# Gathers of gate values spread from one tile per step to one tile in four steps, and the layer norm's last instruction moved later in VectorE's order

## The chip, the cores and the metric

The kernel runs on one core of one Trainium2 chip. The metric is device time in microseconds (us), the median of several executions. Five engines work side by side, each with its own list of instructions, and they meet only through semaphores: TensorE (PE: matmuls, and PEld: its weight loads), VectorE (DVE), ScalarE (ACT), GpSimd (POOL) and SyncE (SP, which here only starts transfers). The profile also gives the clock that TensorE was granted, as a share of its full speed.

## The reference, cut to what matters

2048 users each have a history of 200 items with 128 numbers per item, a mask, an age in hours and a popularity. For each user:

```python
maskf = hist_mask.astype(dt)
decay = jnp.exp(-alpha * hist_age_hours) * maskf
mean_hist = (hist_items * maskf[..., None]).sum(1) / (maskf.sum(1, keepdims=True) + 1e-06)
q = mean_hist @ Wq.T
scores = jnp.einsum('bd,btd->bt', q, hist_items @ Wk.T) * scale + jnp.log(decay + 1e-12)   # masked items: -inf
long_term = softmax(scores) @ (hist_items @ Wv.T)
# the last (up to) 5 of the first cnt items, cnt = number of masked-in items
short_term = (hist_items * lk[..., None]).sum(1) / denom
mean_pop, mean_rec = (hist_popularity * lk).sum(1) / denom, (hist_age_hours * lk).sum(1) / denom
g = jax.nn.sigmoid(stack([mean_pop, mean_rec]) @ gate_w.T + gate_b)
user = g * short_term + (1.0 - g) * long_term
out = (user - mu) / jnp.sqrt(var + 1e-05) * ln_gamma + ln_beta
```

The gate g needs only five popularities and five ages of each user. They lie at a place in memory that depends on the user's mask, so they are fetched by an indirect transfer, a gather.

## The kernel before, in words

Sizes. A **group** is 32 users (two chunks, c = 0 and 1, of 16 users), whose history is one buffer of x with 128 partitions, 2 chunks, 25 columns j and 128 numbers; 64 groups are worked off in 64 **steps**, and six x buffers turn over. Four groups make a **tile** of 128 users; the 16 tiles are the unit of the gate, the short term, the layer norm and the store. The **place** of a step is its number modulo 4. The texts below call a step by its number i and by its place.

What a step does, by engine. Scores are dot products of each item with the user's query. Of the 25 columns, VectorE takes 13 of chunk 0 and 12 of chunk 1, one instruction each (`score`, L767, each with a short read of the accumulator). The rest, 12 and 13 columns, is multiplied by GpSimd, one instruction for a chunk (`multiply`, L363), and summed by ScalarE, an activation and an accumulator read per column (`sum_products`, L444). There is one `products` buffer for each chunk. So GpSimd may write a chunk of group i only when ScalarE has summed that chunk of group i-1 (the semaphore scored_a), and ScalarE may start on it only when GpSimd has finished.

ScalarE's order in step i is: the columns of chunk 1 of group i-1, broken up by `copy_attended` (every second step), by `inverse_deviation` of the layer norm (place 0, L499 and L501), by `copy_attended_t` (place 3) and by `copy_sums` (L478); then the columns of chunk 0 of group i, with `copy_mean` (L485), `copy_query` (L493), the softmax's `exponentials` (L456), `store` (place 0, L505: a wait for result_ready and then a transfer started from ScalarE's own queue) and `exp_gate` between them.

GpSimd's order in step i is: multiply chunk 0; the gathers; multiply chunk 1. The gathers are those of gate values (`fetch_gate_values`, L375: one of popularities and one of ages for a tile, each an indirect transfer) and, at place 3, that of the tile's windows of five items (`fetch_windows`, L387). Before the loop GpSimd fetches the gate values of tiles 0 and 1; in the loop those of tile i + 2 in step i, so steps 0 to 13 have one pair of gathers each, and the later ones none.

VectorE's order in step i puts its 25 score columns in a row, and between them the small work of the group before: `add_logs` (L791; it waits for scored_a of both chunks of group i-1), the maxima and the shift, then `build_attention_weights` (L826) at the end. At place 1 the short term is summed, at place 3 the long term is added, the statistics taken and the value centred, and at place 0 of the next four steps `normalise` (L1023) forms the result. It waits for ScalarE's `inverse_deviation`. It stands after 9 of the 25 columns, before `add_logs`, which stands after 13.

Gates. `GATE_BATCHES` lists (first tile, end tile, step). In that step VectorE forms the gate logits of those tiles (L932 to L949), ScalarE takes an exponential in the next step, and there VectorE forms the gate values (`gate_values`, L956 to L975). Both are chains of tiny instructions, each waiting for the one before. There are three batches, at steps 2, 12 and 28. Who needs them: `weigh_denominators` (place 2) and `short_term` (place 1) of their tiles.

TensorE's order in step i is: the masked sums of group i+1, `project_values` (place 3, waits for `copy_attended_t`), the attention sums of group i-2 in three parts, with the turning of the sums (L600, waits for `copy_sums`) and the queries (L611) between them.

Of the kernel before, what the change touches and what calls it, by code (L numbers as in the profile page):

```python
# [46 lines left out]
FIRST_TILES = 2  # L47
FIRST_GROUPS = 4

GATE_BATCHES = [(0, 4, 2), (4, 8, 12), (8, 16, 28)]  # L50


def batch_of(tile):
# [42 lines left out]
def build(nc, items, mask, age, popularity, Wq, Wk, Wv, gate_w, gate_b, ln_gamma, ln_beta, decay_alpha, out):  # L96
# [24 lines left out]
    with ctx:  # L121
# [201 lines left out]
        def _(pool):  # L323
# [47 lines left out]
            def fetch_gate_values(k):  # L371

                pool.wait_ge(row_idx_ready, 1)
                for values, source in ((pop_win, pop_rows), (age_win, age_rows)):
                    nc.gpsimd.indirect_dma_start(  # L375
                        out=values[:, k.const, :], out_offset=None, in_=source[:, :],
                        in_offset=bass.IndirectOffsetOnAxis(ap=row_idx[:, k.const:k.const + 1], axis=1))\
                        .then_inc(win_loaded[batch_of(k.const)], 16)
# [13 lines left out]
            def step(i):  # L392
                if i.inside(0, GROUPS):
                    multiply(i, 0)
                if (i + FIRST_TILES).inside(FIRST_TILES, TILES):
                    fetch_gate_values(i + FIRST_TILES)
                if i.const % GROUPS_PER_TILE == 3 and i.inside(0, GROUPS):
                    fetch_windows((i - 3).per(GROUPS_PER_TILE))
                if i.inside(0, GROUPS):
                    multiply(i, 1)  # L400
# [315 lines left out]
        def _(dve):  # L716
# [300 lines left out]
            def normalise(k):  # L1017

                dve.wait_ge(rstd_ready, k.times(1, 1))
                dve.wait_ge(centred, k.times(1, 1))  # L1020
                if k.due(16):
                    dve.wait_ge(stored, k.times(16))
                nc.vector.scalar_tensor_tensor(out=result[:, :], in0=user, scalar=rstd, in1=beta[:, :],  # L1023
                                               op0=ALU.mult, op1=ALU.add).then_inc(result_ready, 1)
# [12 lines left out]
            def step(i):  # L1037
# [26 lines left out]
                if behind and d.const % 2 == 0:  # L1064
                    copy_logs(d)
                upto(9)
                if closing:
                    normalise(kc)
                upto(13)
                if i.const == 0:  # L1070
                    copy_turned_logs(2)
# [20 lines left out]
                for w in range(WINDOW):  # L1092
                    if short:
                        short_term(ks, w)
                    if finish:
                        close(kf, w)
                    upto(20 + w)
                for n, (_, _, begin) in enumerate(GATE_BATCHES):
                    if i.const == begin:
# [45 lines left out]
```

## Time and profile before

| what | value |
| --- | --- |
| three runs, median (range) | 656.18 us (652.55 to 658.65) |
| the profiled execution, its own time | 655.42 us |
| its span, first to last instruction | 653.7 us |
| busy: DVE, ACT, PE, POOL | 90%, 88%, 84%, 79% |
| mean granted TensorE clock | 0.942 |
| steps 0 to 63 begin (chunk 0's multiply on GpSimd) | 32.1 us to 626.4 us |

The profiled execution lies 0.76 us under the median of the runs. No single engine is busy all the time; four of them are at 79 to 90%. The start of a step is read here as the start of GpSimd's multiply of chunk 0 (L363, 128x1536), that of a tile as the start of its place 0.

### The profile page before, as it was taken

The page shows a single profiled execution, that of the slowest core. Times are in us where ns is not written, and L with a number is a line of the kernel's source. Part 1 is how long each engine was busy: PE and PEld are TensorE (multiplying, and loading weights), DVE is VectorE, ACT ScalarE, POOL GpSimd, SP SyncE. Part 2 cuts the span into 40 slices and gives each one's busy share as a digit, 9 for nine tenths or more (in the row PEclk, how much of TensorE's full clock was granted, in tenths as well). Part 3 has the DMA queues.
Part 4 walks back from the last instruction along what each step waited for, and adds up shares of the span by engine and source line. Part 5 has one row for each costly group of instructions (what it writes and reads, how often), then busy time and mean ns, then how long its engine had stood idle before and what let it go on. Part 6 is the DMA issues. An engine that isn't in the chain of part 4 may idle for free.

```text
span 653.7 us, 24808 instructions
## 1 busy us (share of the span) xinstructions
PE 549.0 (84%) x7744; PEld 364.7 (56%) x7744; DVE 586.6 (90%) x4291; ACT 574.7 (88%) x3544; POOL 516.7 (79%) x198
## 2 busy tenths in 40 slices
PE   0668898887899888898898888898998888898975
PEld 0434565555666565655566565655666565665653
DVE  4889799698999989998999989999999989999983
ACT  4169798897999999999989999999999999999992
POOL 3499989899787868887778878778888878778870
PEclk9979799798998989989999989899899989899878
DMA  8999799798899989999989999999999999999100
GB/s 300 412 408 366 294 342 342 282 376 321 331 357 357 389 329 388 372 381 373 379 316 393 382 339 386 357 385 371 343 379 392 382 340 383 355 388 371 73 22 8
DMA packets 42034, 220.07 MB, mean 337 GB/s; under 512 B 5168, under 2 KB 7856, under 8 KB 41776
## 3 DMA queue, kind: packets, MB, share of 16 engines
q1 hardware_dynamic: 36144, 211.80, 83.7%
q0 software_dynamic: 2304, 5.33, 2.3%
q10 hardware_dynamic: 3456, 1.38, 0.8%
q8 instruction: 61, 1.00, 0.6%
q14 instruction: 69, 0.57, 0.2%
HBM read 217.44 MB, written 1.05 MB: 334 GB/s over the span
## 4 chain that ended last, share of the span: by engine, by line
ACT 47%; PE 22%; POOL 14%; DVE 7%; issue 7%; DMA 2%; POOLq 1%; ACTq 0%; DVEq 0%
ACT products L444 39%; POOL products L363 10%; PE attn_ps L575 9%; PE sums_ps L575 4%; PE query_ps L611 3%; DVE unused_v L767 2%; POOL pop_win L375 2%; ACT attended L463 2%; PE turn_ps L600 2%; PE turn_ps L663 2%; POOL age_win L375 2%; DMA products<-in_L_rec_Wv_dram 2%; ACT sums_sb L478 2%; ACT mean_t L485 1%; ACT query_sb L493 1%
## 5 line engine op out<-in xcount | busy, mean ns | idle before, releaser
L363 POOL TENSOR_TENSOR products<-x,query_sb 128x1536 f32<-128x1536 f32 (+1 forms) x128 | 461.5, 3609 | 89.2 <-ACT products L444 88.2
L444 ACT ACTIVATE products<-products 128x128 f32<-128x128 f32 x1600 | 470.8, 303 | 14.3 <-POOL products L363 14.1
L767 DVE CUSTOM_DVE_ANT_0 unused_v<-x,query_ps 128x128 bf16<-128x128 f32 x1600 | 382.3, 283 | 1.5 <-ACT query_sb L493 1.5
L444 ACT ACTIVATION_READ_ACCUMULATOR products<-products 128x1 f32 x1600 | 312.6, 195 | 0.0
L575 PE MATMUL attn_ps<-x,attn_w 128*32 128x256 f32 (+1 forms) x3328 | 242.8, 403 | 7.9 <-DVE attn_w L826 7.9
L575 PE MATMUL sums_ps<-x,mask_w 128*32 128x256 f32 (+1 forms) x3328 | 201.3, 379 | 0.0
L575 PEld LDWEIGHTS sums_ps<-x,mask_w 128*32 128x32 f32 (+1 forms) x3328 | 137.7, 111 | 47.4 <-issue 5.9
L575 PEld LDWEIGHTS attn_ps<-x,attn_w 128*32 128x32 f32 (+1 forms) x3328 | 106.6, 114 | 79.6 <-issue 20.4
L767 DVE DVE_READ_ACCUMULATOR2_ANT raw<- 128x1 f32 x1600 | 137.9, 86 | 0.0
L600 PE MATMUL turn_ps<-pick,sums_sb 128*128 128x32 f32 x256 | 41.7, 287 | 51.6 <-ACT sums_sb L478 51.6
L600 PEld LDWEIGHTS turn_ps<-pick,sums_sb 128*128 128x128 f32 x256 | 34.6, 196 | 79.5 <-ACT sums_sb L478 73.3
L826 DVE TENSOR_TENSOR attn_w<-exps,vector_ps 128x800 f32<-128x800 f32 x64 | 63.1, 987 | 5.5 <-ACT exps L456 5.4
L753 DVE SCALAR_TENSOR_TENSOR mask_w<-logs_p,vector_ps 128x800 f32<-128x800 f32 x60 | 59.1, 985 | 0.0
L611 PEld LDWEIGHTS query_ps<-qk,mean_t 128*128 128x128 f32 x256 | 37.9, 213 | 36.7 <-ACT mean_t L485 28.1
L611 PE MATMUL query_ps<-qk,mean_t 128*128 128x128 f32 x256 | 51.5, 330 | 6.7 <-ACT mean_t L485 4.3
L478 ACT ACTIVATE sums_sb<-sums_ps,scales 128x256 f32<-128x256 f32 x64 | 29.8, 466 | 25.8 <-PE sums_ps L575 25.8
L791 DVE CUSTOM_DVE_ANT_0 raw<-raw,vector_ps 128x25 f32<-128x25 f32 x128 | 18.1, 180 | 23.9 <-ACT products L444 23.0
L663 PE MATMUL turn_ps<-pick,attended 128*128 128x32 f32 x256 | 35.1, 281 | 0.7 <-ACT attended L463 0.7
L375 POOL DMA_INDIRECT pop_win<-n_r_hist_popularity_dram,row_idx x16 | 19.1, 1194 | 18.0 <-DVE row_idx L900 15.6
L493 ACT ACTIVATE query_sb<-query_ps 128x256 f32<-128x256 f32 x64 | 24.3, 379 | 9.6 <-PE query_ps L611 9.5
L663 PEld LDWEIGHTS turn_ps<-pick,attended 128*128 128x128 f32 x256 | 31.6, 194 | 1.4 <-ACT attended L463 0.9
L485 ACT ACTIVATE mean_t<-turn_ps 128x256 f32<-128x256 f32 x64 | 23.8, 372 | 5.4 <-PE turn_ps L600 5.3
(113 smaller groups left out, 347.0 us busy)
## 6 DMA issues: line engine op xcount, KB each, us to landing
x<-in_r_hist_items_dram SPq DMA_DIRECT2D x64, 1664.0 KB, 7.8
x<-in_r_hist_items_dram SPq DMA_DIRECT2D x64, 1536.0 KB, 11.4
x<-in_r_hist_age_hours_dram SPq DMA_DIRECT2D x1, 1600.0 KB, 9.2
out_dram<-result ACTq DMA_DIRECT2D x16, 64.0 KB, 3.4
attn_w<-in_r_hist_mask_dram SPq DMA_DIRECT2D x1, 400.0 KB, 4.7
pop_win<-n_r_hist_popularity_dram,row_idx POOLq DMA_INDIRECT x16, 5.2
age_win<-in_r_hist_age_hours_dram,row_idx POOLq DMA_INDIRECT x16, 5.3
window<-in_r_hist_items_dram,row_idx POOLq DMA_INDIRECT x16, 6.8
```

What stands on the lines that cost most here:

```text
L363: nc.gpsimd.tensor_tensor(products[c][:, :, :], x[g.const % X_SLOTS][:, c, SV[c]:J, :], query_sb[g.const % 2][:, c:c + 1, :].to_broadcast( ...
L375: nc.gpsimd.indirect_dma_start(out=values[:, k.const, :], out_offset=None, in_=source[:, :], in_offset=bass.IndirectOffsetOnAxis(ap=row_id ...
L444: ins = nc.scalar.activation(products[c][:, j, :], products[c][:, j, :], ACT.Copy, accum_out=raw[g.const % 2][:, c, SV[c] + j:SV[c] + j + 1])
L478: nc.scalar.activation(sums_sb[:, :, :].rearrange("p s d -> p (s d)"), sums_ps[:, 0:2 * D], ACT.Copy, scale=scales[:, g.const:g.const + 1] ...
L493: nc.scalar.activation(query_sb[g.const % 2][:, :, :].rearrange("p c d -> p (c d)"), query_ps[g.const % 2][:, 0:CHUNKS * D], ACT.Copy).the ...
L575: ins = nc.tensor.matmul(out[at:at + USERS_PER_CHUNK * size, 0:D * size], weights[:, c, j:j + size, :].rearrange("p j b -> p (j b)"), x[g. ...
L600: mm = pe.matmul(mean_t_ps, sums_sb[:, s, :], pick[:, s, :, :].rearrange("p c b -> p (c b)"), start=(s == 0), stop=(s == 1))
L611: mm = pe.matmul(query_ps[g.const % 2][:, D * c:D * (c + 1)], users.rearrange("p b t -> p (b t)"), qk[:, :], start=True, stop=True)
L663: mm = pe.matmul(attended_t_ps[:, at:at + GROUP], attended[:, g.const % 2, s, :], pick[:, s, :, :].rearrange("p c b -> p (c b)"), start=(s ...
L753: nc.vector.scalar_tensor_tensor(out=mask_w[g.const % 2][:, :, :, :].rearrange("p c j b -> p (c j) b"), in0=marks.rearrange("p c (j b) -> ...
L767: ins = nc.vector.tensor_tensor_reduce(unused_v[:, UNUSED_BLOCK * (block % UNUSED_BLOCKS) + at, :], x[g.const % X_SLOTS][:, c, j, :], quer ...
L826: nc.vector.tensor_tensor(attn_w[:, g.const % 2, :].rearrange("p (j b) -> p j b", b=USERS_PER_CHUNK), exps[:, :, :].rearrange("p c (j b) - ...
```

## The change: what it does

Three things. The gate values of tiles 2 and 3 are still gathered in steps 0 and 1, one pair each, but those of tiles 4 to 15 now come one pair per tile at place 2, in steps 2, 6, 10, ... 46. The number of gathers is the same. The gates come in four batches of four tiles, at steps 2, 18, 34 and 50, where there were three, at 2, 12 and 28, the last of eight tiles. And `normalise` stands after 21 columns of a step at place 0, inside the loop over w, where it stood after 9; `add_logs`, the maxima and the shift now come before it.

```diff
-GATE_BATCHES = [(0, 4, 2), (4, 8, 12), (8, 16, 28)]
+GATE_BATCHES = [(0, 4, 2), (4, 8, 18), (8, 12, 34), (12, 16, 50)]
...
                 if i.inside(0, GROUPS):
                     multiply(i, 0)
-                if (i + FIRST_TILES).inside(FIRST_TILES, TILES):
+                if i.inside(0, 4 - FIRST_TILES):
                     fetch_gate_values(i + FIRST_TILES)
+                if i.const % GROUPS_PER_TILE == 2 and i.per(GROUPS_PER_TILE).inside(0, TILES - 4):
+                    fetch_gate_values(i.per(GROUPS_PER_TILE) + 4)
                 if i.const % GROUPS_PER_TILE == 3 and i.inside(0, GROUPS):
                     fetch_windows((i - 3).per(GROUPS_PER_TILE))
...
                 upto(9)
-                if closing:
-                    normalise(kc)
                 upto(13)
...
                     if finish:
                         close(kf, w)
+                    if closing and w == 2:
+                        normalise(kc)
                     upto(20 + w)
```

## Rows read from the trace of the kernel before

**Rows 1.** Waits of the whole span: waiter, whom it waited for: us in total, times, longest.
```profile
POOL products L363 <- ACT products L444: 88.2, 90, 2.4
...
DVE result L1023 <- ACT u L501: 15.0, 14, 2.8
ACT products L444 <- POOL products L363: 14.1, 11, 2.9
```

**Rows 2.** Timeline of GpSimd in step 10: start, duration, what; idle before in brackets.
```profile
137.03 0.99 POOL L375 DMA_INDIRECT pop_win<-n_r_hist_popularity_dram,row_idx  x1 [0.16 <-issue]
...
139.28 7.19 POOL L363 TENSOR_TENSOR products<-x,query_sb 128x1664 f32<-128x1664 f32 x2
```

**Rows 3.** Timeline of GpSimd in steps 50 and 51 (places 2 and 3).
```profile
506.44 3.46 POOL L363 TENSOR_TENSOR products<-x,query_sb 128x1536 f32<-128x1536 f32 x1 [0.49 <-ACT products L444]
511.01 3.75 POOL L363 TENSOR_TENSOR products<-x,query_sb 128x1664 f32<-128x1664 f32 x1 [1.11 <-ACT products L444]
...
518.88 0.99 POOL L387 DMA_INDIRECT window<-in_r_hist_items_dram,row_idx  x1 [0.16 <-issue]
```

**Rows 4.** Timeline of ScalarE: its first column of chunk 1 of group 50.
```profile
514.98 0.33 ACT L444 ACTIVATE products<-products 128x128 f32<-128x128 f32 x1
```

**Rows 5.** Windows: stretch, length, busy PE, PEld, DVE, ACT, POOL, clock, DMA, GB/s.
```profile
60.91:193.19 132.28, 111.90 (x1548) 73.87 (x1546) 116.11 (x876) 115.36 (x719) 118.55 (x53) 0.91 0.88 334
```

**Rows 6.** Windows: step 51 (place 3), then tiles 12 and 14.
```profile
515.26:524.45 9.19, 8.73 (x144) 5.76 (x140) 9.19 (x68) 8.71 (x57) 8.22 (x3) 1.00 0.96 384
...
488.86:524.45 35.59, 31.91 (x489) 21.61 (x484) 34.62 (x263) 35.08 (x223) 29.87 (x9) 1.00 0.99 381
561.36:598.52 37.16, 33.40 (x489) 22.41 (x484) 34.76 (x263) 35.38 (x223) 29.89 (x10) 0.95 0.95 366
```

**Rows 7.** Windows of the eleven tiles 4 to 14: the row of their sum.
```profile
sum 405.33, PE 362.65 PEld 243.60 DVE 385.05 ACT 388.36 POOL 328.55; mean PE 32.97 PEld 22.15 DVE 35.00 ACT 35.31 POOL 29.87
```

**Rows 8.** Windows: steps 28 to 30 with a gate batch, and 48 to 50.
```profile
303.93:332.84 28.91, 23.98 (x369) 16.42 (x364) 27.93 (x212) 26.91 (x169) 21.64 (x6) 1.00 0.94 354
488.86:515.26 26.40, 23.19 (x352) 15.85 (x346) 25.43 (x196) 26.37 (x168) 21.66 (x7) 1.00 1.00 380
```

**Rows 9.** Windows of VectorE: gate logits of step 28, gate values of step 29.
```profile
311.94:313.84 1.90, 1.66 (x11) 1.00 0.95 236
323.15:324.70 1.55, 1.34 (x11) 1.00 1.01 412
```

**Rows 10.** Timeline of VectorE in step 48: normalise, add_logs, the 22nd column, the attention weights.
```profile
492.58 0.35 DVE L1023 SCALAR_TENSOR_TENSOR result<-vector_ps,u,beta 128x128 f32<-128x128 f32 x1 [0.74 <-ACT u L501]
...
493.81 0.18 DVE L791 CUSTOM_DVE_ANT_0 raw<-raw,vector_ps 128x25 f32<-128x25 f32 x1
...
496.24 0.28 DVE L767 CUSTOM_DVE_ANT_0 unused_v<-x,query_ps 128x128 bf16<-128x128 f32 x1
...
497.11 0.99 DVE L826 TENSOR_TENSOR attn_w<-exps,vector_ps 128x800 f32<-128x800 f32 x1
```

**Rows 11.** Timeline of ScalarE in step 48 around the store.
```profile
493.59 0.19 ACT L444 ACTIVATION_READ_ACCUMULATOR products<-products 128x1 f32 x1
...
495.80 0.34 ACTq L505 DMA_DIRECT2D out_dram<-result  x1
...
...
496.98 0.30 ACT L444 ACTIVATE products<-products 128x128 f32<-128x128 f32 x1
```

**Rows 12.** Timeline of TensorE: the projection of step 7 and that of step 51.
```profile
105.27 0.49 PE L673 MATMUL max_ps<-wv_t,attended_t 128*128 128x128 f32 x2 [1.67 <-ACT attended_t L470]
...
518.26 0.49 PE L673 MATMUL max_ps<-wv_t,attended_t 128*128 128x128 f32 x2 [0.46 <-ACT attended_t L470]
```

**Rows 13.** Windows: the 7.5 us behind that projection of step 7.
```profile
105.27:112.76 7.49, 7.49 (x120) 5.48 (x124) 6.28 (x44) 5.58 (x34) 6.71 (x6) 1.00 0.89 311
```

**Rows 14.** Timelines: VectorE's longest instruction at the start, GpSimd's first gather beside it.
```profile
23.81 3.48 DVE L909 SCALAR_TENSOR_TENSOR x<-attn_w,x 128x3200 f32<-128x3200 uint8 x1
...
23.98 4.34 POOL L375 DMA_INDIRECT pop_win<-n_r_hist_popularity_dram,row_idx  x1 [15.57 <-DVE row_idx L900]
```

## Prediction

> **What bounds the kernel now.** I read the table of waits first. The two largest entries of the loop are one handover seen from both sides: GpSimd waited 88.2 us for ScalarE to free a products buffer, ScalarE 14.1 us for products [rows 1]. So in most steps ScalarE has enough work queued and GpSimd stands idle, and in a few it is the other way round. The timelines of GpSimd say which. In step 10 a pair of gathers stands between the two multiplies: from the end of the first multiply (0.16 us before 137.03) to the second at 139.28 it takes 2.41 us, and the second multiply and the next step's first follow each other without a gap [rows 2]. GpSimd is never idle there: it sets the pace. In step 50, without gathers, it waits 1.11 us before chunk 1 and 0.49 us before chunk 0 [rows 3]: ScalarE sets the pace. The windows give the sizes: steps 3 to 15 last 132.28 us, or 10.18 us each [rows 5]; the eleven tiles behind them sum to 405.33 us, or 36.85 us a tile and 9.21 us a step [rows 7].
>
> A tile is not always the same. Tile 12 takes 35.59 us at a granted clock of 1.00, tile 14 takes 37.16 us at 0.95 [rows 6]. In the same answer 8 of the eleven tiles show 0.95 and 3 show 1.00: once in most tiles the clock falls from 2.4 to 1.2 GHz for a short stretch after TensorE has been idle, and ScalarE then waits for late sums. A fall costs 37.16 - 35.59 = 1.57 us.
>
> **The gathers that leave steps 3 to 13.** Of the 14 pairs of the loop, those of steps 0, 1, 2, 6 and 10 stay where they are. Nine leave steps 3 to 13 and arrive at steps 14, 18, ... 46. So I price steps 3 to 15 anew, as one clean step 3 (9.19 us [rows 6]) with 0.3 us that step 2's pair still leaves to it, and three tiles of 36.85 us plus the stall of one pair, S. With S = 1.08 (next part) that is 9.5 + 3 x 37.93 = 123.3 us against 132.28 [rows 5]: **-9.0 us**. Bounds: with three tiles as clean as tile 12 it is -12.8; with three as slow as tile 14 and S = 1.3, it is -7.4.
>
> **What a pair costs at place 2.** In step 50 chunk 1's multiply starts at 511.01, just when ScalarE frees the buffer, 1.11 us after chunk 0's multiply has ended. A pair in between makes that 2.41 [rows 2, 3], so it starts 1.30 us later. It ended at 514.76, and ScalarE began to sum it at 514.98 [rows 3, 4]: a slack of 0.22 us. S = 1.30 - 0.22 = 1.08 us, in which ScalarE stands still. Who else waits: GpSimd's next multiply, which had 0.49 us of idle time and now starts 0.8 us later; behind it the window gather and chunk 1 of step 51, which stay ahead of a ScalarE that is 1.08 us late. The delay comes before `copy_attended_t` and `copy_sums` in ScalarE's list, so TensorE and VectorE, which wait for these, move with it, and nothing later in the tile takes it back: in the clean tile ScalarE is busy 35.08 of 35.59 us [rows 6]. The eight pairs of steps 18 to 46 fall in tiles 4 to 11, which had none: 8 x 1.08 = **+8.6 us**. Ends: 0, if idle time that I don't see covers it, and 8 x 1.30 = 10.4. I take 8.6: of the 13 steps at place 2 without gathers, for which this one stands here, 11 have a slack of 0.22 to 0.36 us.
>
> A gather's own price could be another. The first one lasted 4.34 us where the later ones take 0.94 to 0.99, and it began 0.17 us after a VectorE instruction of 3.48 us [rows 14]; it ended about 1 us after that. The Trainium skill (SBUF - State Buffer, "SBUF: two separate sides") says that GpSimd and a VectorE instruction in a two-port mode or with two SBUF inputs exclude each other for the whole instruction; by that rule a pair put beside such an instruction would wait it out. What VectorE runs while the new pair would be issued in step 50 are score columns, as it was in step 10, so I add nothing; a pair that did meet one would cost up to 3.4 us more.
>
> **The gates.** Logits take VectorE 1.90 us and values 1.55 us [rows 9], nearly the same for four tiles as for eight, since they are chains of tiny instructions. One batch is added. The old batch of steps 28 and 29 made steps 28 to 30 last 28.91 us against 26.40 in clean steps [rows 8]: 2.5 us of price for 3.45 us of work. The new ones begin at place 2. VectorE's idle time that can take them: ScalarE's 1.08 us stall, where the step has a pair, and at place 0 the idle before `add_logs`. That idle is what is left when normalise goes: its wait began at 491.84, four columns of 0.21 us end at 492.67, and `add_logs` started at 493.81 [rows 10], so 1.14 us. Left over at place 0 are 3.45 - 1.08 - 1.14 = 1.2 us for the batches of steps 18 and 34, and 2.3 us for that of step 50, which has no pair. Sum 4.7, less the old 2.5: +2.2. The other end is 0, as the tiles with the old batch and the one behind it ran without a clock fall, which gave the price back. I take **+1.5**. Nobody waits for gates: their first users stand two steps behind the batch's values.
>
> **normalise.** At its old place VectorE waited 15.0 us in 14 of its 16 instructions [rows 1]. But `add_logs` started at 493.81, right at the end of ScalarE's last accumulator read of that chunk (493.59 + 0.19) [rows 10, 11]. VectorE only waited earlier instead of there: the gain is 0. At its new place it pushes the remaining columns and the attention weights back by 0.27 us, and TensorE needs those a step later: 0. What is behind it is the store, which waits for the result in ScalarE's list. It was issued at 495.80; the next column behind it started at 496.98 [rows 11]. The result now ends at 496.24 + 0.35 = 496.59 [rows 10], and the issue takes 0.34 us: 496.93, just in time. I take **+0.5 us** for 15 stores that are just in time (about 0.03 each); ends 0 and 0.34 x 15 = 5.1. The Trainium skill (Perfetto Trace Analysis, "DMA Instruction - HWDGE (DVE, Sync)") has the semaphore wait of such a transfer and its issue occupy the sequencer itself, so that nothing behind it is queued. The row agrees in so far as the store was issued 1.05 us before the exponential that precedes it in the list. By that rule a late result stops ScalarE; if a transfer waited beside ScalarE's other work, the term would be 0.
>
> **Sum.** -9.0 + 8.6 + 1.5 + 0.5 = +1.6 us on the profiled execution: 655.4 + 1.6 = 657.0. That execution is 0.8 us under the median, so the median should come to about 658.
>
> **Rivals.** (1) *Slower by clock falls at place 3.* TensorE waits 0.46 us for `copy_attended_t` in step 51 [rows 12]; with the stall that is 1.54 us in one piece, in the eleven tiles with a pair behind step 2. If each such idle brought a fall of 1.57 us, it would be +17; from four more falls than now (4 x 1.57 = 6.3) on, the kernel is slower by over 1%. Against it: step 7 had such an idle of 1.67 us and the clock stayed at 1.00 behind it [rows 12, 13]. For it: falls do come now after idle times of this size elsewhere. With five more, +1.6 + 7.9: 666. Chance 0.2. (2) *Slower by the store.* VectorE's lateness passes to ScalarE at every place 0, not only after gates: 0.34 x 15 = +5.1, and the gates at their +2.2: 1.6 + 4.6 + 0.7 = +6.9, 663; it decides once the result comes over 0.3 us late in each tile. The row has it just in time, so 0.06. (3) *Faster by fewer falls.* Tiles of 38 us meet the clock's falls in another rhythm than those of 37; if six of the eight falls behind step 16 go: 1.6 - 9.4 = -7.8, 648. Nothing in the rows says that idle time gets shorter, so 0.1. (4) *The stall is covered*, the term of 8.6 is near 0: 1.6 - 8.6 = -7.0, 649. Against it stand 0.22 us of slack; 0.05. (5) *A pair meets a VectorE instruction that locks it out* by the skill's rule: 12 pairs x 3.4 = +41 at most; nothing of that kind runs there: 0.01.
>
> **How the numbers follow.** The forecast, within 1% of the time before, has 0.58; what a measurement of this kernel tells from no change is about 1%, or 6.6 us, since its three runs span 6.1 us. Faster by over 1%: rivals 3 and 4 but for 0.01, 0.14. Slower by over 1%: rivals 1, 2 and 5 (0.27) but for 0.04 that end inside, and 0.02 of the forecast's upper end, 0.25. Within 1%: 0.61. The range reaches from rival 3 to just beyond rival 1: 648 to 668. The forecast's own range, by the bounds of the terms and two falls either way, is 652 to 664.
>
> **What would show it.** Steps 3 to 15 at about 123 us instead of 132. Between two steps at place 3, GpSimd idle before chunk 1 of place 2 gone and ScalarE waiting about 1.1 us for products there, some twelve times; its total wait for products rises over 14.1 us only a little, as the early waits go. VectorE's wait of 15.0 us at normalise gone, and its wait at `add_logs` up by about as much. Tiles 4 to 11 at about 38 us, tiles 12 to 14 as before but for the gates. Wrong would be: tiles 4 to 11 at 37 us (the stall is covered), a clock under 1.00 more than once in a tile, or ScalarE idle behind the store.

## The result and the profile after

The changed kernel takes 650.88 us (median of 8 runs, 647.93 to 651.97) beside 653.51 us for the kernel before on the same chip (8 runs, 650.48 to 658.65). The ratio is 0.9941, 95% interval 0.9912 to 0.997. A second measurement gave 0.9945 (0.9927 to 0.9963). So the change makes the kernel faster by 0.6%, 3 to 4 us, where a time 1.6 us over that of before was forecast. The time lies in the stated range, but it moved the other way. The profiled execution of the changed kernel is the fastest of its eight (647.93 us, span 646.1); that of before, 655.42 us, lies above its median. The two traces therefore differ by 7.6 us, twice the difference of the medians, and a second trace of the changed kernel (span 649.1) stands beside the first wherever sizes matter.

Two words are used below. A **fall** is a short stretch in which TensorE is granted 1.2 GHz instead of 2.4; a tile with one shows a mean clock of 0.95 or 0.96. A tile is **clean** when its clock stays at 1.00 and it holds no gate batch.

Windows of the changed kernel; columns are stretch, length, busy PE, PEld, DVE, ACT, POOL, granted clock, DMA share, GB/s. First steps 3 to 15, then steps 16 to 62, then the tiles 6, 7, 9 (which holds part of a gate batch) and 12:

```profile
61.58:180.57 118.99, 103.40 (x1544) 69.64 (x1544) 113.14 (x859) 114.13 (x718) 103.41 (x37) 0.99 0.96 371
180.57:618.93 438.36, 385.33 (x5635) 257.54 (x5627) 413.48 (x3132) 415.43 (x2602) 365.17 (x121) 0.97 0.91 349
...
256.64:293.41 36.77, 31.94 (x488) 21.63 (x484) 34.55 (x263) 35.28 (x223) 31.74 (x11) 1.00 0.96 369
293.41:331.41 38.00, 33.33 (x488) 22.30 (x484) 34.66 (x263) 35.39 (x223) 31.73 (x11) 0.96 0.93 358
...
369.44:407.01 37.57, 32.14 (x487) 21.41 (x482) 36.45 (x273) 35.30 (x223) 31.73 (x12) 1.00 0.94 362
...
481.87:517.63 35.76, 31.41 (x470) 20.66 (x466) 34.31 (x265) 35.25 (x224) 29.85 (x9) 1.00 0.97 377
```

Steps 3 to 15 fell from 132.28 us [rows 5] to 118.99; GpSimd's busy time there fell from 118.55 to 103.41, and the granted clock rose from 0.91 to 0.99. Steps 16 to 62 rose from 433.20 us (the same stretch of before, from 193.19 to 626.39, whose waits are shown further down) to 438.36. A clean tile with the stall of a pair takes 36.77 us, one without it 35.76.

The stall itself is where the prediction put it. GpSimd of the changed kernel in steps 46 and 47 (start, duration, what; idle before in brackets):

```profile
462.77 3.47 POOL L363 TENSOR_TENSOR products<-x,query_sb 128x1536 f32<-128x1536 f32 x1 [0.48 <-ACT products L446]
466.39 0.99 POOL L375 DMA_INDIRECT pop_win<-n_r_hist_popularity_dram,row_idx  x1
467.68 0.94 POOL L375 DMA_INDIRECT age_win<-in_r_hist_age_hours_dram,row_idx  x1 [0.30 <-issue]
468.63 7.17 POOL L363 TENSOR_TENSOR products<-x,query_sb 128x1664 f32<-128x1664 f32 x2
```

and ScalarE behind it, which waits for that chunk:

```profile
471.24 0.20 ACT L446 ACTIVATION_READ_ACCUMULATOR products<-products 128x1 f32 x1
472.42 0.31 ACT L446 ACTIVATE products<-products 128x128 f32<-128x128 f32 x1 [0.98 <-POOL products L363]
```

The pair stands in GpSimd's way for 2.39 us between the multiplies, and ScalarE stands still for 0.98 us. A clean tile grew by 36.77 - 35.59 [rows 6] = 1.18 us, of which 0.10 is the store's (experiment 9): 1.08 for the pair, as worked out. TensorE waits 1.55 us for `copy_attended_t` in step 47, where 1.54 had been worked out, and the clock stays at 1.00 behind it:

```profile
475.67 0.49 PE L675 MATMUL max_ps<-wv_t,attended_t 128*128 128x128 f32 x2 [1.55 <-ACT attended_t L472]
```

### The profile page after: what moved, and what is told of

Read it like the earlier page. It is cut to its first block, busy times and chain, and to the rows that moved or that the text cites. A ratio compares the mean times of both kernels' runs of the same rounds, so it can differ in the third digit from the quotient of the medians.

```text
span 646.1 us, 24828 instructions
## 1 busy us (share of the span) xinstructions
PE 540.9 (84%) x7744; PEld 359.6 (56%) x7744; DVE 587.0 (91%) x4309; ACT 573.9 (89%) x3545; POOL 516.5 (80%) x198
## 4 chain that ended last, share of the span: by engine, by line
ACT 45%; PE 19%; POOL 16%; DVE 13%; issue 4%; DMA 2%; POOLq 1%; ACTq 0%; DVEq 0%
ACT products L446 37%; POOL products L363 13%; PE attn_ps L577 8%; DVE unused_v L769 5%; PE sums_ps L577 4%; PE query_ps L613 3%; ACT sums_sb L480 2%; PE turn_ps L602 2%; DMA products<-in_L_rec_Wv_dram 2%; POOL pop_win L375 2%; POOL age_win L375 2%; ACT query_sb L495 1%; ACT attended L465 1%; PE turn_ps L665 1%; ACT mean_t L487 1%
## 5 line engine op out<-in xcount | busy, mean ns | idle before, releaser
L577 PE MATMUL attn_ps<-x,attn_w 128*32 128x256 f32 (+1 forms) x3328 | 235.0, 393 | 7.3 <-DVE attn_w L828 7.3
L577 PEld LDWEIGHTS attn_ps<-x,attn_w 128*32 128x32 f32 (+1 forms) x3328 | 103.7, 112 | 75.3 <-DVE attn_w L828 12.1
L769 DVE DVE_READ_ACCUMULATOR2_ANT raw<- 128x1 f32 x1600 | 133.8, 84 | 0.0
## 6 DMA issues: line engine op xcount, KB each, us to landing
x<-in_r_hist_items_dram SPq DMA_DIRECT2D x64, 1536.0 KB, 11.2
```

Source lines behind the costliest of these rows:

```text
L577: ins = nc.tensor.matmul(out[at:at + USERS_PER_CHUNK * size, 0:D * size], weights[:, c, j:j + size, :].rearrange("p j b -> p (j b)"), x[g. ...
L769: ins = nc.vector.tensor_tensor_reduce(unused_v[:, UNUSED_BLOCK * (block % UNUSED_BLOCKS) + at, :], x[g.const % X_SLOTS][:, c, j, :], quer ...
```

## The experiments

Each was timed beside the kernel before on the same chip, in three sets on three chips; before had a median of 655.4 or 655.5 us in each.

**1. normalise alone.**

```diff
                 upto(9)
-                if closing:
-                    normalise(kc)
...
+                    if closing and w == 2:
+                        normalise(kc)
                     upto(20 + w)
```

> The kernel before with normalise alone moved behind 21 columns. Theory A (VectorE only waited earlier for what it waits for anyway): wait of 15 us at normalise goes, the wait at add_logs rises by about as much, and the store, which now comes just too late, costs about 0.1 us in each of 15 tiles: +0 to +2 us against before, ratio 1.000 to 1.003. Rival B (the freed wait of VectorE is the gain of the whole change): -3 us or more, ratio 0.995 or less, and the rest of the change is worth nothing.

Measured: 655.19 us, ratio 0.9994 (0.9965 to 1.0024). VectorE's waits in its trace (waiter, whom it waited for: us in total, times, longest) have no normalise any more:

```profile
DVE raw L791 <- ACT products L444: 43.4, 34, 4.0
```

In the kernel before the same wait at `add_logs` was 23.0 us, and that at normalise 15.0 [rows 1]: 38.0 together, 43.4 now.

```profile
DVE raw L791 <- ACT products L444: 23.0, 23, 2.2
```

The wait moved and nothing was gained. Theory A holds; the freed wait is not what the change lives on.

**2. All but normalise.** The changed kernel with `normalise(kc)` back behind `upto(9)`.

> The changed kernel with normalise back at its old place: gathers one tile in four steps, gates in four batches. Theory A (the gathers carry the change): the whole gain is here, ratio 0.990 to 0.996, steps 3 to 15 take 118 to 121 us instead of 132, tiles 4 to 11 take about 36.7 us when clean. Rival B (normalise is the gain): ratio 0.998 or more.

Measured: 649.63 us, ratio 0.9918 (0.9891 to 0.9946). Its steps 3 to 15 take 121.05 us and its clean stall tiles 36.68 us. The whole gain is here, and perhaps 0.2% more than in the full change. The intervals overlap, but two costs of the late normalise in the full change have this sign: the store's 0.10 us in each of 15 tiles (experiment 9), and a result that comes late behind a gate batch. Step 52 of the changed kernel, behind the batch of step 50, and ScalarE in it:

```profile
517.63:528.85 11.22, 10.26 (x163) 6.74 (x156) 11.01 (x81) 9.42 (x59) 7.21 (x2) 1.00 0.95 352
```

```profile
527.34 0.34 ACTq L507 DMA_DIRECT2D out_dram<-result  x1
527.73 0.31 ACT L446 ACTIVATE products<-products 128x128 f32<-128x128 f32 x1 [1.02 <-DVE result L1025]
```

ScalarE stands still for 1.02 us until the result is there and its store is started, and step 52 takes 11.22 us. With normalise at its old place, in this experiment, it takes 10.61 us and ScalarE has no such wait.

**3. The changed kernel again, for a second trace.**

> The changed kernel once more, on the chip of the runs below, for a second profile. All theories: 649 to 652 us, ratio 0.990 to 0.995. Open is how its tiles 1 to 11, which all have the stall of a pair, split into clean ones (36.7 us) and ones with a clock fall (38.0 us). Additive theory (the stall adds to a tile as it was): falls in 8 to 9 of the 11, as in 13 of 16 such tiles before. Displacement theory (a tile with a stall is hit less often): 4 to 7 of the 11.

Measured: 651.6 us, ratio 0.9945 (0.9927 to 0.9963). Its steps 3 to 15 take 120.14 us, steps 16 to 62 take 438.74 us. Falls hit 5 of its 11 tiles with a stall (tiles 3, 5, 7, 8 and 11; the first trace: 4, 5, 7, 8 and 11; experiment 2: 7). In tiles 4 to 11 alone that is 5 and 4 of 8 in the two traces of the changed kernel. In the trace of before 6 of these 8 tiles had a fall (five at place 0, that of tile 6 at place 2), in that of experiment 1 7. So the count lies where the displacement theory had it, but these are counts of one trace each.

**4. No gathers in the loop, new batches.** The changed kernel, with

```diff
+            nc.gpsimd.memset(pop_win[:, FIRST_TILES:TILES, :], 0.0).then_inc(consts_built, 1)
+            nc.gpsimd.memset(age_win[:, FIRST_TILES:TILES, :], 0.0).then_inc(consts_built, 1)
...
-                if i.inside(0, 4 - FIRST_TILES):
-                    fetch_gate_values(i + FIRST_TILES)
-                if i.const % GROUPS_PER_TILE == 2 and i.per(GROUPS_PER_TILE).inside(0, TILES - 4):
-                    fetch_gate_values(i.per(GROUPS_PER_TILE) + 4)
...
```

> The changed kernel without the gathers of gate values of tiles 2 to 15: their values are set to zero once at the start, so their gates are computed from zeros. The difference to the changed kernel is the price of the 14 pairs where they now stand. Stall theory: 12 pairs at place 2 at 1.08 to 1.2 us and about 1 us for those of steps 0 and 1, 14 us: about 637 us. Rival (clock falls take the room, a tile without stall falls more often): 5 to 8 us less than the changed kernel, 643 to 646.

Measured: 639.87 us, ratio 0.9774 (0.9723 to 0.9825). The 14 pairs of the changed kernel cost 651 - 640 = 11 us, 0.8 us each: less than the additive 14, more than the rival's 5 to 8. Windows of this kernel, steps 3 to 15, steps 16 to 62, and tile 5, which begins behind the gate batch of step 18:

```profile
58.14:176.76 118.62, 106.35 (x1568) 71.07 (x1564) 114.14 (x864) 114.05 (x718) 97.81 (x31) 0.97 0.97 374
176.76:610.99 434.23, 386.97 (x5642) 257.78 (x5634) 413.21 (x3132) 414.95 (x2602) 350.10 (x106) 0.97 0.91 352
...
213.92:251.51 37.59, 32.94 (x504) 22.00 (x500) 37.38 (x280) 35.31 (x223) 29.84 (x10) 1.00 0.94 362
```

Steps 16 to 62 take 434.23 us without the eight pairs and 438.36 and 438.74 us with them: 4.1 to 4.5 us for eight stalls of 1.08, half of their sum. The other half is not all falls. Without a stall in the tile before it, the batch of step 18 makes tile 5 take 37.59 us where a clean one of this kernel takes 35.68: 1.91 us, and that of step 34 costs as much. In the changed kernel the batch of step 34 leaves 0.80 us in tile 9 (37.57 against 36.77), as VectorE does part of it while it would have waited for the stalled ScalarE (so the prediction reckoned, with 1.2 us left), and that of step 18 none in tile 5, which has a fall as well (37.98 against 38.00 in tile 7, a fall and no batch). That is 3.0 us of the half; the falls, 6 of the 8 tiles here against 5 and 4 with the stalls, make the rest.

Steps 3 to 15 take 118.62 us without and 118.99 to 120.14 with three pairs. The pairs of steps 0 to 2 cost more: from the first multiply to step 3 it is 26.26 us without and 29.57 and 29.53 with them, 3.3 us. Differences of single executions make up the rest of the 11.

**5. No gathers in the loop, old batches.** The same cut in the kernel before.

> The kernel before (old batches, old place of normalise) without the gathers of gate values of tiles 2 to 15, whose values are set to zero at the start, so that their gates are computed from zeros. The difference to the kernel before is the price of 14 pairs in 14 steps in a row. If GpSimd sets the pace there (2 multiplies and a pair, 9.6 us, 10.8 us with the window gather, against 9.2 us), steps 3 to 15 fall from 132 to about 118 us and the kernel costs 16 to 18 us less, 638 to 640 us, ratio 0.973 to 0.976: more than the 11 us that the 14 pairs cost in the changed kernel. Rival (a pair costs the same wherever it stands): 11 us less, 644 us, ratio 0.983.

Measured: 642.96 us, ratio 0.9801 (0.9765 to 0.9838). The 14 early pairs cost 655.4 - 643.0 = 12.5 us, less than the 16 to 18 expected and more than the rival's 11; by ratios 1.99% against about 1.7% for the pairs of the changed kernel. Neither expectation holds well: the new places of the gathers are worth about 0.3% (2 us), and the intervals of the two ratios overlap. Steps 3 to 15 took 123.63 us here and not 118, though no gather is left in them: in tile 1 the clock stayed at 1.2 GHz from 73.3 to 87.0 us, and the tile took 41.30 us. So how long these steps take hangs on the falls there as well as on GpSimd's pace, and the changed kernel had none and one in its tiles 1 to 3. This trace is of the longest of the six executions (646.43 us).

**6. Batches alone.**

```diff
-GATE_BATCHES = [(0, 4, 2), (4, 8, 12), (8, 16, 28)]
+GATE_BATCHES = [(0, 4, 2), (4, 8, 18), (8, 12, 34), (12, 16, 50)]
```

> The kernel before with the four gate batches of the changed kernel (steps 2, 18, 34, 50 instead of 2, 12, 28); gathers and normalise as before. Here no stall of a pair covers the batches at 18 and 34. Theory (a batch costs what is left of its 3.45 us behind 1.1 us of idle VectorE at place 0): three batches at about 2 us against one at 2.5 us and one hidden behind GpSimd: +2 to +4 us, ratio 1.003 to 1.006. Rival (the gates' new steps are part of the gain): ratio 0.998 or less.

Measured: 653.46 us, ratio 0.9969 (0.9947 to 0.999). My theory fell: a batch more, and 2 us less. Windows of this kernel, step 52 with a batch behind it, the tile that begins with it, and steps 16 to 62:

```profile
524.09:534.68 10.59, 9.62 (x148) 6.33 (x144) 10.38 (x80) 9.42 (x59) 7.21 (x2) 1.00 0.93 347
524.09:561.03 36.94, 32.95 (x504) 21.98 (x500) 36.73 (x279) 35.29 (x223) 29.87 (x10) 1.00 0.95 367
...
193.37:624.46 431.09, 384.03 (x5643) 256.04 (x5634) 413.97 (x3132) 414.46 (x2602) 350.22 (x106) 0.98 0.92 355
```

Step 52 takes 10.59 us against 9.24 in a clean tile (488.86 to 498.10 of before): a batch costs 1.35 us at place 0. But its tile keeps the clock at 1.00 and takes 36.94 us, less than the 37.16 us of a tile with a fall [rows 6]. The three tiles with a late batch and the three behind them had no fall, and 5 of the tiles 4 to 14 fell against 8 of before. So three batches cost no more than the falls that are missing; those at steps 28 and 12 are gone, and steps 16 to 62 take 431.09 us instead of 433.20. That a batch prevents a fall is my reading and not shown: in experiment 1 both the tile with the batch of step 28 and the one behind it had one.

**7. A stall made by hand.** The kernel before, with idle copies on ScalarE ahead of chunk 1's columns at place 3 of steps 19 to 63: three of them, and in a second kernel six.

```diff
+                if place == 3 and i.inside(19, GROUPS):
+                    for n in range(3):
+                        nc.scalar.activation(spare[:, :], ident[:, :], ACT.Copy).then_inc(spared, 1)
+                        spares[0] += 1
+                        act.wait_ge(spared, spares[0])
                 if behind:
                     sum_products(i - 1, 1, 0, 3)
...
```

> The kernel before with three idle copies on ScalarE (each waits for the one before, about 0.35 us each, 1.05 us together) ahead of chunk 1's columns at place 3 of steps 19 to 63, twelve times: it makes the stall of a pair by hand, with the gathers left where they were. Additive theory: 12 x 1.05 = 12.6 us more, 668 us, ratio 1.019. Displacement theory (falls grow fewer with the stall, as the tiles of the changed kernel suggest, which cost 0.5 to 0.7 us and not 1.08): 6 to 8 us more, 662 us, ratio 1.009 to 1.013, and falls in 4 to 7 of the 11 tiles 4 to 14 instead of 8.

Measured with three: 665.92 us, ratio 1.0164 (1.0129 to 1.0198). 10.5 us more, between the two theories. Two tiles of this kernel, 6 and 10:

```profile
268.30:304.91 36.61, 31.90 (x488) 21.60 (x484) 34.69 (x263) 36.01 (x226) 29.91 (x9) 1.00 0.96 371
421.52:459.45 37.93, 33.31 (x488) 22.21 (x484) 34.75 (x264) 36.23 (x226) 29.86 (x10) 0.96 0.93 359
```

A clean tile grew by 36.61 - 35.59 = 1.02 us: the stall adds in full to a clean tile, and so does a fall (37.93 - 36.61 = 1.32). But of its tiles 4 to 14, leaving out tile 7 with its gate batch, 6 of 10 had a fall against 8 of 10 before, so their mean is 37.41 us against 36.72, 0.69 more instead of 1.02. Tile 7 alone took 42.06 us against 38.10, which brings the total back near the additive sum. 2.9 us of that lie in its step at place 3, step 31: it took 13.15 us at a clock of 0.74, against 10.22 in the other tiles, and the clock fell there in a wait of TensorE of 2.40 us. With 6 falls against 8 in ten tiles of one trace each, this is weak evidence for either theory.

> The same with six idle copies, 2.1 us, twelve times. Additive theory: 25 us more, 680 us, ratio 1.038. Displacement theory gives no sure number here: once all falls are gone nothing more can be displaced, so at least 12 x (2.1 - 1.1) = 12 us more, 667 us; and if the longer idle of TensorE brings falls of its own: up to 690 us.

Measured with six: 685.02 us, ratio 1.0458 (1.0382 to 1.0533), over four runs of 674.74, 679.99, 690.06 and 691.87 us at mean granted clocks of 0.953, 0.941, 0.920 and 0.916. The first two alone lie 3.4% over before. With runs so far apart the time doesn't decide between the theories. In the trace, of the 674.74 us run, tiles 4 to 7 and tiles 8 to 14:

```profile
191.75:354.18 162.43, 138.17 (x1935) 91.17 (x1930) 142.61 (x1067) 148.49 (x911) 119.35 (x36) 0.93 0.88 335
354.18:617.59 263.41, 223.31 (x3380) 151.22 (x3376) 242.90 (x1835) 258.51 (x1591) 209.21 (x64) 1.00 0.94 361
```

The four tiles take 40.6 us each at a clock of 0.93, the seven behind them 37.63 us each at 1.00 without a single fall. Tile 7 has the gate batch of step 28; the three before it run the same instructions as the seven and take 41.95, 40.80 and 39.20 us. Their long falls are at place 3, where the handmade stall is. TensorE in step 19 and in step 35 (start, duration, what; idle before in brackets):

```profile
224.53 0.79 PE L680 MATMUL max_ps<-wv_t,attended_t 128*128 128x128 f32 x2 [2.50 <-ACT attended_t L472]
```

```profile
385.61 0.49 PE L680 MATMUL max_ps<-wv_t,attended_t 128*128 128x128 f32 x2 [2.50 <-ACT attended_t L472]
```

Both follow the same 2.50 us of waiting. Behind the first the clock was at 1.2 GHz and the step took 14.22 us (0.76 in the mean), behind the second it stayed at 1.00 and the step took 11.24. It is the same at place 0 of the kernel before, in tile 12, which had no fall, and tile 13, which had one a microsecond later:

```profile
492.96 0.41 PE L600 MATMUL turn_ps<-pick,sums_sb 128*128 128x32 f32 x2 [1.72 <-ACT sums_sb L478]
```

```profile
528.55 0.63 PE L600 MATMUL turn_ps<-pick,sums_sb 128*128 128x32 f32 x4 [1.72 <-ACT sums_sb L478]
```

So the length of this wait alone doesn't tell whether a fall comes. What does is open; the traces show only that like tiles can stay without falls for long.

**8. Gathers where GpSimd has room.** First the pair split, ages ahead of chunk 0 at place 2, popularities ahead of chunk 0 at place 0:

```diff
...
             def step(i):
+                if i.const % 2 == 0 and i.inside(2, 4 * (TILES - 4) + 1):
+                    fetch_gate_values(Step((i.const + 2) // 4 + 3), ((0,), (1,))[i.const % 4 == 2])
                 if i.inside(0, GROUPS):
                     multiply(i, 0)
                 if i.inside(0, 4 - FIRST_TILES):
                     fetch_gate_values(i + FIRST_TILES)
-                if i.const % GROUPS_PER_TILE == 2 and i.per(GROUPS_PER_TILE).inside(0, TILES - 4):
-                    fetch_gate_values(i.per(GROUPS_PER_TILE) + 4)
```

> The changed kernel with each late pair split: the gather of ages stands before the multiply of chunk 0 at place 2, that of popularities before the multiply of chunk 0 at place 0 of the next tile (steps 2 to 48). The stall theory (a pair between the multiplies of place 2 finds 0.2 us of slack, a single gather before chunk 0 finds 0.53 + 0.89 us at place 2 and 0.85 + 1.33 us at place 0, and takes 1.25): the stall of 1.08 us in twelve tiles is gone, 13 us less than the changed kernel, about 638 us, ratio to before about 0.977. Rival (GpSimd's total work is what costs, wherever the gathers stand): within 2 us of the changed kernel, ratio 0.991 to 0.997. A second rival: clock falls come back in the shorter tiles, and half of the 13 us is lost: 644.

Measured: 641.95 us, ratio 0.9808 (0.9761 to 0.9855): 9 us less than the changed kernel, and 2 us over the one without the gathers. The second half of the loop shows a split pair around tile 11's start and at its place 2 (GpSimd of this kernel):

```profile
436.77 0.99 POOL L376 DMA_INDIRECT pop_win<-n_r_hist_popularity_dram,row_idx  x1 [0.16 <-issue]
437.78 3.46 POOL L363 TENSOR_TENSOR products<-x,query_sb 128x1536 f32<-128x1536 f32 x1
442.40 3.73 POOL L363 TENSOR_TENSOR products<-x,query_sb 128x1664 f32<-128x1664 f32 x1 [1.16 <-ACT products L447]
...
455.98 0.99 POOL L376 DMA_INDIRECT age_win<-in_r_hist_age_hours_dram,row_idx  x1
456.99 3.47 POOL L363 TENSOR_TENSOR products<-x,query_sb 128x1536 f32<-128x1536 f32 x1
460.89 3.73 POOL L363 TENSOR_TENSOR products<-x,query_sb 128x1664 f32<-128x1664 f32 x1 [0.44 <-ACT products L447]
```

Behind each single gather and multiply GpSimd still waits for ScalarE (1.16 and 0.44 us). The work is the same, and the stall is gone: clean tiles 4 and 6 take 35.69 and 35.68 us. The rival, that GpSimd's total work counts, is out. The second one came in part: 4 of the 13 us are missing, and 10 of the tiles 1 to 14 had a fall in this trace against 7 in each trace of the changed kernel.

> The changed kernel with the whole late pair ahead of the multiply of chunk 0 at place 0 (steps 4 to 48). It takes 2.5 us there, and finds 0.85 us of idle GpSimd and 1.33 us of slack before ScalarE reads chunk 0. Slack theory: a stall of 0.3 us in twelve tiles instead of 1.08, 9 us less than the changed kernel before clock falls take their share: 641 to 645 us, ratio 0.979 to 0.985. Rival (a pair costs the same wherever it stands): 650 to 652 us.

For the whole pair ahead of chunk 0 at place 0: measured 647.57 us, ratio 0.9899 (0.986 to 0.9938). That is 3 to 4 us less than the changed kernel, and 2.6 us above the expected range. The stall is small, as expected: five of its tiles take 37.34 to 37.39 us, 0.3 over the 37.05 us of a fallen tile without a stall. But 7 of its tiles 4 to 11 had a fall, against 5 and 4 in the changed kernel, and the eighth holds a gate batch. Most of the stall went, and more falls came.

**9. The store.** The split kernel with `if closing and w == 0:` for normalise, 19 columns in instead of 21.

> The split gathers with normalise after 19 columns instead of 21, so that the store is issued before ScalarE needs the room behind it. Theory: the 0.1 us that each of 15 tiles loses at the store comes back, clean tiles of 35.55 us instead of 35.68, 1 to 2 us less than the split alone: 640 to 641 us, ratio 0.976 to 0.980, hardly to be told from it by the times; the trace decides. Rival: no change in the clean tiles.

Measured: 640.24 us, ratio 0.9767 (0.9728 to 0.9806), the fastest version. By the times it can't be told from the split alone. Step 56 (place 0, no gather, no fall) of the split kernel, and then of this one:

```profile
549.08:558.41 9.33, 7.51 (x112) 5.27 (x108) 8.19 (x64) 9.30 (x59) 7.20 (x3) 1.00 0.98 369
```

```profile
546.43:555.66 9.23, 7.42 (x109) 5.17 (x104) 8.43 (x64) 9.20 (x59) 7.19 (x2) 1.00 1.01 377
```

0.10 us come back in this step. In the changed kernel, ScalarE around the store of step 48 shows where they went:

```profile
489.62 0.40 ACTq L507 DMA_DIRECT2D out_dram<-result  x1
489.84 0.24 ACT L458 ACTIVATE exps<-raw 128x50 f32<-128x50 f32 x1
490.06 0.31 ACT L446 ACTIVATE products<-products 128x128 f32<-128x128 f32 x1
```

The exponential, which stands ahead of the store in the list, ran while the transfer was issued; the column behind it started when the issue had ended (490.02), 0.22 us after the start of the exponential. In the kernel before that had been 0.13 us [rows 11]. The only clean tile among this kernel's tiles 4 to 11 is tile 10. Tiles 10 and 4 of the split kernel, tile 10 of this one, and tile 4 of experiment 10's kernel, which has the same place of normalise:

```profile
401.89:437.78 35.89, 32.07 (x491) 21.73 (x487) 34.97 (x267) 35.38 (x224) 31.86 (x11) 1.00 0.99 382
180.56:216.25 35.69, 31.33 (x469) 20.50 (x464) 34.24 (x265) 35.18 (x223) 31.84 (x11) 1.00 0.99 381
```

```profile
399.83:435.52 35.69, 31.92 (x489) 21.62 (x484) 34.89 (x267) 35.18 (x224) 31.83 (x11) 1.00 0.99 380
```

```profile
183.22:218.77 35.55, 31.25 (x469) 20.43 (x464) 34.16 (x265) 35.04 (x222) 31.86 (x12) 1.00 0.99 383
```

Like tiles compared, a clean tile becomes shorter by 0.20 and 0.14 us, and the expected 35.55 is met in tile 4.

**10. An earlier start.** Experiment 9's kernel with only tile 0's pair ahead of the loop, the pairs of tiles 1 to 3 in steps 0 to 2, and the first gate batch at step 3.

```diff
-            for k in range(FIRST_TILES):
-                fetch_gate_values(Step(k))
+            fetch_gate_values(Step(0))
...
```

> The kernel with split gathers (late ages before chunk 0 at place 2, popularities before chunk 0 at place 0) and two more edits: only tile 0's pair stands before the loop, the pairs of tiles 1, 2 and 3 in steps 0, 1 and 2, the first gate batch at step 3; normalise after 19 columns instead of 21. Theory: the first multiply starts 2.5 us earlier, the pair added to step 2 costs 1.1 us back, the store comes before ScalarE needs the room behind it (0.1 us in 15 tiles): 2 to 3 us less than with the split alone, 639 us, ratio 0.976. Rival: the start is paced by the first loads and not by GpSimd, and nothing is gained: 642 us, ratio 0.981.

Measured: 643.51 us, ratio 0.9817 (0.9785 to 0.9848). Nothing is gained, as the rival had it; against experiment 9's 640.24 us it is rather 3 us more, with intervals that overlap. GpSimd's first multiply started at 29.62 us, 2.8 us earlier than in the split kernel, but step 1's second one waited 2.91 us for ScalarE, and ScalarE for TensorE:

```profile
ACT sums_sb L480 <- PE sums_ps L577: 7.7, 2, 4.2
```

Between 29 and 63 us ScalarE waited 7.7 us for TensorE's sums. The start is paced by TensorE's late sums and not by GpSimd. The longest piece, 4.2 us, fell while TensorE worked at a granted clock of 0.54 (41.02 to 46.52 us), behind two waits of 1.5 us for VectorE's copies of the logs. Whether the first loads stand behind that, as the rival said, is not shown.

## Why the prediction was wrong, step by step

**The stall S = 1.08 us: right.** The pair takes 2.4 us, the slack is 0.2 us, ScalarE is idle for 0.98 us, and a clean tile grows by 1.08 us.

**Adding it to the average tile: wrong, the step that failed.** I set a tile with a pair at 36.85 + 1.08 = 37.93 us, and added 8 x 1.08 us to tiles 4 to 11 as they had been. The 36.85 was a mean of clean tiles, of tiles with a fall and of one with a gate batch; I took it that falls and batches would cost the same beside a stall. They didn't. The tiles 4 to 11 of the three traces, in us:

| tiles 4 to 11 | before | changed | changed, second trace |
| --- | --- | --- | --- |
| all eight | 295.7 | 301.3 | 300.2 |
| eight clean tiles | 8 x 35.59 | 8 x 36.77 | 8 x 36.78 |
| tiles with a fall, and what the falls add | 6, 8.4 | 5, 6.2 | 4, 5.0 |
| what the gate batches add | 2.5 | 0.8 | 0.8 |

Stalls and stores added 9.4 us, the 8.6 of the forecast and 0.8 for the stores. Falls gave back 2.2 and 3.4 us and the gates 1.7, so the eight tiles grew by 5.6 and 4.5 us. By the forecast's own terms they should have grown by 8.8: 8.6 for the pairs, 0.2 for the stores, and nothing for the gates, since most of the gates' 1.5 lies in tile 13. ScalarE's waits in steps 16 to 62 show what went. Before:

```profile
ACT sums_sb L478 <- PE sums_ps L575: 9.1, 9, 1.3
ACT mean_t L485 <- PE turn_ps L600: 3.6, 11, 0.4
ACT query_sb L493 <- PE query_ps L611: 3.6, 17, 0.5
```

After:

```profile
ACT products L446 <- POOL products L363: 7.8, 8, 1.0
ACT query_sb L495 <- PE query_ps L613: 5.7, 17, 0.9
ACT mean_t L487 <- PE turn_ps L602: 3.5, 11, 0.3
ACT sums_sb L480 <- PE sums_ps L577: 2.7, 5, 1.1
ACT products L446 <- DVE result L1025: 1.8, 2, 1.0
```

The eight stalls came, 7.8 us. Waits for sums and queries, which is how a fall reaches ScalarE, fell from 12.7 to 8.4 us. The last row of the second list is new: the result that comes late behind a gate batch, in steps 36 and 52. A stall and a fall are both idle time of ScalarE, and each adds nearly in full to a clean tile (experiment 7); what shrank is the number of falls, from 6 in 8 tiles to 5 and 4, and the price of one, from 1.4 us in the mean (1.13 to 1.66) to 1.2. The counts are of single traces, but all runs point the same way: the granted clock of a whole execution was 0.935 to 0.949 in the 17 runs of before and 0.950 to 0.962 in the 12 of the changed kernel beside them (experiment 3). Why fewer tiles fall is open, since the same wait of TensorE comes with a fall in one tile and without one in the next (experiment 7).

**Steps 3 to 15: right in kind, too small.** I had -9.0 with ends at -12.8 and -7.4. Measured -13.3, -12.1 and -11.2 (the two traces and experiment 2). The same step failed: the three tiles came out clean (36.25, 36.79 and 36.78 us in the first trace; one fall in the second, two in experiment 2), so the value lay at the end that I had called "as clean as tile 12". The average of 36.85 holds 1.26 us a tile of falls and gate batch, 3.8 us for three tiles, and that is nearly all of the 4.3 us missed. How much of that is chance is not shown: without any gather there, experiment 5's trace took 123.63 us for these steps, and experiment 4's 118.62.

**The gates: wrong sign.** I took +1.5 us between 0 and +2.2. Experiment 6 gives -0.3%, -2 us. That is for the batches alone, in the kernel before. In the changed kernel the batch of step 50 leaves 1.9 us at place 0 (11.22 us against 9.33), near the 2.3 that I had; of it 1.02 is ScalarE's wait for the late result, and with normalise at its old place it is 1.35 (experiment 6). The batch of step 34 leaves 0.8 and not 1.2, and that of step 18 nothing, as its tile had a fall too. And I took the lower end as no cost, though the text itself said that the tiles with the old batch and the one behind it ran without a fall. In experiment 6 a batch costs 1.35 us in a tile that keeps its clock, where a fall would have cost 1.33 to 1.57; three of these against one that cost 2.5 [rows 8] and three falls fewer is a gain.

**normalise and the store: right but for the gate batches.** No gain at the old wait; the wait moved to `add_logs`, where it stands as 1.15 us in step 48 against the 1.14 worked out (VectorE of the changed kernel):

```profile
486.81 0.18 DVE L793 CUSTOM_DVE_ANT_0 raw<-raw,vector_ps 128x25 f32<-128x25 f32 x1 [1.15 <-ACT products L446]
```

The store cost 0.10 us and not 0.03, 1.5 us in 15 tiles against 0.5. What I had left out is normalise behind a gate batch: there the result came late, and ScalarE stood idle behind the store for 0.80 us in step 36 and 1.02 us in step 52, which I had named as a sign of being wrong.

**The rivals.** Falls at place 3 (rival 1) did not come: the new idle of TensorE there left the clock alone in both traces. With longer waits made by hand the mechanism exists, at 2.40 and 2.50 us, though not each time (experiment 7). Rival 2, ScalarE stopped by a late result, came in two tiles with gate batches and not in all. Rival 3, fewer falls in another rhythm, had 0.1: one or two of the eight falls behind step 16 went and not six, but those in steps 3 to 15 went as well, three of three in the first trace and two in the second. I priced it as an event of its own, where it belonged into each term that lengthened a tile. Rival 4, a covered stall, is out: the stall is there in full. No gather of the loop was locked out (0.94 and 0.99 us each), so rival 5 is out as well.

**The base.** I forecast from three runs of before with a median of 656.18; over 17 and 23 runs it was 655.4 and 655.5. That is 0.1%, and doesn't decide the sign.

## What to carry to other kernels

When a stall or a chore is added to a loop whose iterations sometimes suffer something else (here a clock fall), take the price from a clean iteration but don't add it to the mean one: count how often the other thing hits before and after, since it can become rarer or more frequent. Nor do delays in one tile simply add: a gate batch cost 1.9 us in a tile without a stall, 0.8 us in one with a stall, and nothing in one with a stall and a fall. Where an engine sets the pace only in part of a loop, look for the place in the iteration with both idle time before and slack behind: the same 14 pairs that cost 12.5 us in a row and 11 us with twelve of them at place 2 cost 2 us when those twelve were split over two such places. And a transfer issued from a busy compute engine's list should find its input ready some instructions early.

## What the runs showed of the hardware that I had not expected

With the same instructions, a tile took 37.63 us seven times in a row at a full clock, and 39.2 to 42.0 us in three tiles shortly before (experiment 7). The same wait of TensorE, 2.50 us, was followed by a fall in one step and by none in another. The four runs of that kernel lie 2.5% apart, and the longer they are, the lower is their granted clock (0.953 to 0.916), so a difference of 2% between executions of one kernel can go with the falls alone. And at a transfer in ScalarE's list, the instruction ahead of it ran during the issue of 0.34 to 0.40 us while the one behind it waited for its end. The Trainium skill (Perfetto Trace Analysis, "DMA Instruction - HWDGE (DVE, Sync)") has the issue hold up the sequencer; the trace agrees, at 0.10 us a store whose result is just in time, and at 1.02 us of idle ScalarE where the result was late.
